# Stage seams of a fused attention, window-attention and MLP kernel: weights and tables loaded a stage ahead, statistics moved by one row with shifted-identity matmuls

## The diff under test

The raw weights, tables and masks of the window stage are loaded from the attention stage's queue (for layer one) and from the start of the MLP stage (for layer two; the second MLP stage loads the same again). The rotary tables are scaled by VectorE within the attention's period 0, or in periods 0 and 1 of the MLP stage. The MLP's weights are loaded at the start of the window stage, and `w_1` is split in its last periods. The separate blocks of constants and of statistics are gone: the statistics are moved with f32 matmuls against slices of a 128x384 array that holds an identity in its middle third, and their arithmetic, unchanged, stands at the head of the MLP block.

```diff
-        attention_stage(nc, t, m, quad, banks)
+        m["ident"] = m["shifts"][:, 128:256]
+        window = window_weights(nc, ctx)
+        attention_stage(nc, t, m, quad, banks, window)
         m["half_stats"] = sb("half_stats", [128, 2, SEQS * TILES, 6])
-        window = window_buffers(nc, ctx)
+        window_buffers(nc, ctx, window)
         mlp = mlp_buffers(nc, ctx, window)
-        constants(nc, ctx, t, window, mlp)
         with nc.Fori(0, DEPTH) as layer:
-            window_stage(nc, t, m, quad, banks, window, layer)
-            mlp_stage(nc, t, m, banks, mlp, layer, out)
-
-
...
-def constants(nc, ctx, t, window, mlp):
-
-    loaded = ctx.enter_context(nc.semaphore("const_loaded"))
-    names = ("rope", "head_sum", "mask_q", "mask_k", "head_row")
-    with nc.Block() as block:
-        @block.sync
-        def _(sp):
-            for name in names:
-                sp.dma_start(window[name][:], t["b_" + name]).then_inc(loaded, 16)
-            sp.wait_ge(loaded, 16 * len(names))
-
-        @block.vector
-        def _(dve):
-            nc.vector.memset(window["hT"][64:128, 0:1], 0.0)
-            dve.wait_ge(loaded, 16 * len(names))
-            nc.vector.memset(mlp["zeros"][:], 0.0)
-            nc.vector.memset(window["ones"][:], 1.0)
-            nc.vector.memset(window["parts"][:], 0.0)
-
-
+            window_stage(nc, t, m, quad, banks, window, mlp, layer)
+            mlp_stage(nc, t, m, banks, window, mlp, layer, out)
+
+
+def load_weights(sp, t, w, at):
+
+    for name in ("w_qk", "w_v", "w_o", "scales"):
+        dst = w[name] if name in ("w_qk", "w_v") else w[name][:]
+        sp.dma_start(dst, t["b_" + name][at]).then_inc(w["sems"]["w_in"], 16)
+
+
+def high_weights(nc, w):
+
+    for name in ("w_qk", "w_v"):
+        nc.scalar.activation(w[name + "_hi"][:], w[name], ACT.Copy).then_inc(w["sems"]["w_hi"], 1)
+
+
+def low_weights(nc, w):
+
+    for name in ("w_qk", "w_v"):
+        nc.vector.tensor_tensor(w[name + "_lo"][:], w[name], w[name + "_hi"][:].bitcast(F32),
+                                ALU.subtract).then_inc(w["sems"]["w_lo"], 1)
+
+
+def scaled_tables(nc, w, side):
+
+    for half in range(2):
+        sc = w["scales"][:, 2 * side + half:2 * side + half + 1]
+        nc.vector.tensor_scalar(w["tab_c"][:, side, half, :], w["rope"][:, side, 0, :], sc, None, ALU.mult
+                                ).then_inc(w["sems"]["tables"], 1)
+        nc.vector.tensor_scalar(w["tab_s"][:, side, half, :], w["rope"][:, side, 1, :], sc, -1.0 if half else 1.0,
+                                ALU.mult, ALU.mult).then_inc(w["sems"]["tables"], 1)
+
+
...
             for s in range(2):
                 sp.dma_start(xa[:, rows(s), :], x_tiles[s]).then_inc(x_in[s], 16)
+            load_weights(sp, t, window, 0)
+            for name in ("rope", "head_sum", "mask_q", "mask_k", "head_row"):
+                sp.dma_start(window[name][:], t["b_" + name]).then_inc(window["sems"]["const_in"], 16)
...
+            def next_weights(k):
+                if k == 0:
+                    nc.vector.memset(window["hT"][64:128, 0:1], 0.0)
+                    nc.vector.memset(window["ones"][:], 1.0)
+                    nc.vector.memset(window["parts"][:], 0.0)
+                if k in (3, 5):
+                    dve.wait_ge(window["sems"]["w_in"], 64)
+                    dve.wait_ge(window["sems"]["const_in"], 80)
+                    scaled_tables(nc, window, k // 5)
+
             def period(p, par):
                 for k in range(16):
+                    if isinstance(p, int) and p == 0:
+                        next_weights(k)
...
         def _(sp):
 
-            for name in ("w_qk", "w_v", "w_o", "scales"):
-                sp.dma_start(g[name] if name in ("w_qk", "w_v") else g[name][:], t["b_" + name][bass.ds(layer, 1)].rearrange("l p n -> p (l n)")).then_inc(s_["w_in"], 16)
+            for name in ("w_1", "w_2", "b_1", "norm"):
+                sp.dma_start(mlp[name][:], t["c_" + name][bass.ds(layer, 1)].rearrange("l p n -> p (l n)")).then_inc(mlp["sems"]["w_in"], 16)
+            sp.dma_start(mlp["b_2"][:], t["L0_ffn_b2"][bass.ds(layer, 1)].broadcast_to([128, D])).then_inc(mlp["sems"]["w_in"], 16)
 
...
             pe.wait_ge(s_["w_in"], 64 * (layer + 1))
-            pe.wait_ge(s_["w_lo"], 2 * (layer + 1))
 
...
                     pe.wait_ge(s_["hT_lo"], count(s, 1))
+                    if isinstance(s, int) and s == 0:
+                        pe.wait_ge(s_["w_lo"], 2 * (layer + 1))
...
-            dve.wait_ge(s_["w_in"], 64 * (layer + 1))
-
-            for side in range(2):
-                for half in range(2):
-                    sc = g["scales"][:, 2 * side + half:2 * side + half + 1]
-                    nc.vector.tensor_scalar(g["tab_c"][:, side, half, :], g["rope"][:, side, 0, :], sc, None,
-                                            ALU.mult).then_inc(s_["tables"], 1)
-                    nc.vector.tensor_scalar(g["tab_s"][:, side, half, :], g["rope"][:, side, 1, :], sc, -1.0 if half else 1.0,
-                                            ALU.mult, ALU.mult).then_inc(s_["tables"], 1)
-
             dve.wait_ge(s_["w_hi"], 2 * (layer + 1))
-            for name in ("w_qk", "w_v"):
-                nc.vector.tensor_tensor(g[name + "_lo"][:], g[name], g[name + "_hi"][:].bitcast(F32),
-                                        ALU.subtract).then_inc(s_["w_lo"], 1)
+            low_weights(nc, w)
             dve.wait_ge(s_["tables"], 8 * (layer + 1))
 
...
+                if isinstance(p, int) and p == SEQS:
+                    dve.wait_ge(mlp["sems"]["w_hi"], layer + 1)
+                    nc.vector.tensor_tensor(mlp["w_1_lo"], mlp["w_1"][:], mlp["w_1_hi"].bitcast(F32),
+                                            ALU.subtract).then_inc(mlp["sems"]["w_lo"], 1)
 
...
+                if isinstance(p, int) and p == SEQS:
+                    act.wait_ge(mlp["sems"]["w_in"], 80 * (layer + 1))
+                    act.wait_ge(s_["qk_mm"], count(SEQS - 1, 4, 3))
+                    nc.scalar.activation(mlp["w_1_hi"], mlp["w_1"][:], ACT.Copy).then_inc(mlp["sems"]["w_hi"], 1)
 
...
-    with nc.Block() as block:
-        @block.sync
-        def _(sp):
-            sp.wait_ge(s_["zero_stats"], layer + 1)
-            for lo, hi in ((0, 112), (112, 127)):
-                sp.dma_start(g["moved"][lo + 1:hi + 1, :, :], stats[lo:hi, 1, :, :]).then_inc(s_["stats_in"], 16)
-            odd, even = slice(1, N, 2), slice(0, N, 2)
-            sp.dma_start(g["moved"][0:1, odd, :], stats[127:128, 1, even, :]).then_inc(s_["stats_in"], 16)
-            for name in ("w_1", "w_2", "b_1", "norm"):
-                sp.dma_start(g[name][:], t["c_" + name][bass.ds(layer, 1)].rearrange("l p n -> p (l n)")).then_inc(s_["w_in"], 16)
-            sp.dma_start(g["b_2"][:], t["L0_ffn_b2"][bass.ds(layer, 1)].broadcast_to([128, D])).then_inc(s_["w_in"], 16)
-
-            sp.wait_ge(s_["rb"], 2 * (layer + 1))
-            for lo, hi in ((0, 112), (112, 127)):
-                sp.dma_start(rb_next[lo:hi], rb[lo + 1:hi + 1]).then_inc(s_["next_in"], 16)
-            sp.dma_start(rb_next[127:128, :, 0, :], rb[0:1, :, 1, :]).then_inc(s_["next_in"], 16)
-            sp.dma_start(rb_next[127:128, 1, 1, :], rb[0:1, 1, 0, :]).then_inc(s_["next_in"], 16)
-            sp.dma_start(rb_next[127:128, 0, 1, :], g["zeros"][0:1, 0:SEQS]).then_inc(s_["next_in"], 16)
-            sp.wait_ge(s_["next_in"], 80 * (layer + 1))
-            sp.sem_inc(s_["sp_held"], 1)
-            sp.wait_ge(s_["w_in"], 80 * (layer + 1))
-            sp.sem_inc(s_["sp_held"], 1)
-
-        @block.vector
-        def _(dve):
-
-            nc.vector.bn_stats(g["zero_stats"][:], g["zeros"][0:1, 0:64]).then_inc(s_["zero1"], 1)
-            dve.wait_ge(s_["zero1"], layer + 1)
-            nc.vector.tensor_copy(g["moved"][0:1, 0:N:2, :], g["zero_stats"][:].unsqueeze(1).broadcast_to([1, N // 2, 6])
-                                  ).then_inc(s_["zero_stats"], 1)
-            dve.wait_ge(s_["zero_stats"], layer + 1)
-            dve.wait_ge(s_["stats_in"], 48 * (layer + 1))
-            nc.vector.tensor_copy(stats[:, 1, :, :], g["moved"][:]).then_inc(s_["stats_set"], 1)
-            dve.wait_ge(s_["stats_set"], layer + 1)
-
...
-            dve.wait_ge(s_["w_hi"], layer + 1)
-            nc.vector.tensor_tensor(g["w_1_lo"], g["w_1"][:], g["w_1_hi"].bitcast(F32), ALU.subtract).then_inc(s_["w_lo"], 1)
-
...
+            pool.wait_ge(s_["w_in"], 80 * (layer + 1))
+            pool.sem_inc(s_["pool_held"], 1)
+
...
+            load_weights(sp, t, window, 1)
+
...
+            shifts = m["shifts"]
+            next_row, last_to_first = shifts[:, 127:255], shifts[:, 255:383]
+            row_before, first_to_last = shifts[:, 129:257], shifts[:, 1:129]
+            moved = bank_s[:, 0:N * 6].rearrange("p (n e) -> p n e", e=6)
+            nc.tensor.matmul(moved, next_row, stats[:, 1, :, :], start=True, stop=False, skip_group_check=True)
```

(108 more changed lines are left out.)

29 lines of the change are left out of this document (removed).

## The computation

```python
# x: (32, 256, 128) f32
x = x + attn(layernorm(x))            # 16 heads of 8, causal, rope
x = x + ffn(layernorm(x))             # two layers, residual within:

def _layer(x, wqkv, qs, ksc, wo, lg, lb, w1, b1, w2, b2):
    h = shift_token(x)                # second half of the features from the row before
    q, k, v = split(h @ wqkv)         # 8 heads of 64
    q = l2norm(q) * qs;  k = l2norm(k) * ksc
    q, k = rotary_xpos(q, k)
    o = local_attention(q, k, v)      # windows of 64, with the window before
    x = x + o @ wo
    h = shift_token(x)
    h = (h - mean(h)) / sqrt(var(h) + 1e-5) * lg + lb
    a, g = split(h @ w1 + b1)
    return x + (a * gelu(g)) @ w2 + b2
```

## The kernel as it stood

| stretch of the span | what stands there | us |
|---|---|---|
| 0 to 13.8 | first loads, until VectorE's first instruction | 13.8 |
| 703.9 to 721.4 | attention's last z to the first projection of the first window stage | 17.5 |
| 714.5 to 716.1 | in it: ScalarE's two high halves of the weights | 1.6 |
| 716.6 to 718.5 | in it: VectorE's two low halves | 1.8 |
| 719.3 to 721.4 | in it: the first hT copies, its residual, up to the projection | 2.1 |
| 1391.0 to 1406.2 | last statistics to the first xn of the first MLP stage | 15.2 |
| 1534.6 to 1551.9 | last sum of the first MLP stage to the first projection of the second window stage | 17.4 |
| 2223.7 to 2238.8 | last statistics to the first xn of the second MLP stage | 15.1 |

### Profiler output for the unedited kernel

One profiled execution on the slowest core, in us unless ns is written; L12 is line 12 of the kernel. 1 busy time (PEld: TensorE's weight loads), 2 busy tenths in 40 slices (PEclk: granted clock), 3 DMA queues, 4 the chain that ended last, 5 costly groups with the idle time before them and its releaser, 6 DMA issues. The chain is left out here.

```text
span 2369.9 us, 79421 instructions
## 1 busy us (share of the span) xinstructions
PE 2107.0 (89%) x28672; PEld 1613.7 (68%) x28672; DVE 1602.5 (68%) x3857; ACT 1197.6 (51%) x2449; POOL 942.2 (40%) x1551
## 2 busy tenths in 40 slices
PE   5988888888865999999999969859999999999699
PEld 3555555555534777777777759847777777777598
DVE  3677777777734777777777738646777777777386
ACT  1566666666632444444444438624444444444386
POOL 1455555555533333333333205433333333333055
PEclk7899999999956999999999989969999999999899
DMA  3000000000001111111111101111111111111011
GB/s 109 2 1 0 0 0 0 0 0 0 1 15 35 29 28 27 27 27 27 27 27 27 28 16 36 45 28 29 28 27 27 27 27 27 27 27 28 16 34 38
DMA packets 68751, 54.30 MB, mean 23 GB/s; under 512 B 7684, under 2 KB 66992, under 8 KB 68528
## 3 DMA queue, kind: packets, MB, share of 16 engines
q1 hardware_dynamic: 68656, 53.04, 9.2%
HBM read 10.54 MB, written 8.39 MB: 8 GB/s over the span
## 5 line engine op out<-in xcount | busy, mean ns | idle before, releaser
L795 POOL TENSOR_TENSOR b_unit<-b_rot_c,b_rot_s 128x256 f32<-128x256 f32 x512 | 387.7, 778 | 811.6 <-DVE b_rot_s L1076 509.5
L559 DVE TENSOR_REDUCE a_row_max<-quad 128x2 f32<-128x256 f32 (+1 forms) x512 | 261.0, 551 | 110.2 <-PE quad L415 107.2
L1075 DVE TENSOR_TENSOR b_rot_c<-bank,b_tab_c 128x512 f32<-128x512 f32 x256 | 176.6, 690 | 228.4 <-ACT b_sq_all L1185 221.0
L281 POOL TENSOR_SCALAR_AFFINE_SELECT a_probs<-a_probs 128x256 f32<-128x256 f32 x512 | 196.8, 409 | 267.7 <-ACT a_probs L676 266.0
L676 ACT ACTIVATE a_probs<-quad 128x768 f32<-128x768 f32 x256 | 207.7, 811 | 174.1 <-PE quad L427 152.8
L1185 ACT ACTIVATE b_sq_all<-bank 128x512 f32<-128x512 f32 x256 | 152.5, 596 | 267.0 <-PE bank L846 267.0
L1039 DVE TENSOR_REDUCE b_row_max<-quad 128x4 f32<-128x512 f32 (+1 forms) x256 | 198.8, 819 | 105.5 <-PE quad L895 105.5
L1166 ACT ACTIVATE b_probs<-quad 128x1280 f32<-128x1280 f32 x128 | 158.7, 1240 | 177.9 <-PE quad L925 177.9
L844 PE MATMUL bank<-b_hT_hi,b_w_qk_hi 128*128 128x256 f32 x512 | 175.3, 342 | 34.1 <-DVE b_rot_s L1076 25.9
L1076 DVE TENSOR_TENSOR b_rot_s<-bank,b_tab_s 128x512 f32<-128x512 f32 x256 | 174.2, 680 | 0.0
L1092 DVE TENSOR_TENSOR b_heads<-b_unit,b_rep 128x512 f32<-128x512 f32 x256 | 164.2, 683 | 0.0
(11 more groups left out here) (173 smaller groups left out, 5680.3 us busy)
## 6 DMA issues: line engine op xcount, KB each, us to landing
b_rep<-b_rn SPq DMA_DIRECT2D x256, 128.0 KB, 2.6
out<-c_res SPq DMA_DIRECT2D x64, 128.0 KB, 1.8
xa<-L_attn_x_dram SPq DMA_DIRECT2D x32, 128.0 KB, 2.1
a_sel_raw<-a_sel_dram SPq DMA_DIRECT2D x1, 1024.0 KB, 8.3
b_sq_all<-b_w_qk_dram SPq DMA_DIRECT2D x2, 512.0 KB, 3.7
c_w<-c_w_dram SPq DMA_DIRECT2D x2, 342.0 KB, 3.1
b_rope<-b_rope_dram SPq DMA_DIRECT2D x1, 512.0 KB, 3.3
b_sq_all<-b_w_v_dram SPq DMA_DIRECT2D x2, 256.0 KB, 4.2
```

What stands on the lines that cost most here:

```text
L281: nc.gpsimd.affine_select(out=diag, in_=diag, pattern=[[0, 2], [1, 128]], compare_op=ALU.is_ge, fill=0.0, base=0, channel_multiplier=-1).t ...
L559: nc.vector.tensor_reduce(row_maxs[par][:, i, h:h + 2], pair_s[:, :, cols], AX.X, ALU.max).then_inc(max_set, 1)
L795: nc.gpsimd.tensor_tensor(g["unit"][u][:, half, :], g["rot_c"][u % 2][:, half, :], g["rot_s"][u % 2][:, 1 - half, :], ALU.add).then_inc(s_ ...
L1075: nc.vector.tensor_tensor(g["rot_c"][u % 2][:], src, g["tab_c"][:, u % 2], ALU.mult).then_inc(s_["rot"], 1)
```

## Expected

TensorE was taken to limit the steady periods, with gains only where it stands still. The seams' 33.4 us less, with 0.7 and about 2.5 us given back, led to 2337 us, range 2331 to 2344.

## Measured

Run time went down by 1.2%.

The changed kernel took 2338.75 us, the median of four runs (2336.09 to 2340.28), against 2366.27 us before (2364.01 to 2370.98): a ratio of 0.9879 with a 95% interval of 0.9864 to 0.9894, or 27.5 us less. The profiled execution took 2340.28 us; its span is 2338.7 us, 31.2 less than that of before. The two profiled executions lie 31.2 us apart (2371.49 and 2340.28) where the medians lie 27.5 apart, as the one of before lay 5.2 us above its median and the one of after 1.5.

What follows compares the result with a forecast made beforehand.

Steps and rivals of the forecast that it cites:

- attention to window stage: Seam after the attention: without the constants' and weights' loads, the projection starts near 709.3 instead of 721.39, 12 us less.
- window to MLP stage: Seam into the MLP stage: DMA copies and w_1 load go; first xn 7.4 us earlier, 14.9 over two layers.
- MLP to second window stage: Seam after the first MLP stage: loads, tables, splits ran ahead, late table-set load stays; projection 6.5 us earlier.
- the hT residual: Seam after the attention: the three hT copies and this residual stay on the chain, about 2.1 us together.
- 1.2 and 1: MLP seam: 1.2 us of logarithm, exponential and product; 1 us to move scale and offset's 224 columns with their copy.
- The give-back: Costs set against the gain: 0.7 us at the start for the larger identity, about 2.5 us for the table products.
- The way to slower: Weights' 1.8 MB or new layout stretch attention and window periods by 2%: some 40 us, near 2375; slower 0.02.

## Afterwards

### Why the prediction was right

**The main cause.** The four seams between stages, where TensorE had stood idle waiting for loads and row moves by DMA, fell from 65.2 to 33.5 us in the traces, and that is all of the gain: 31.7 us there, while all the rest together grew by 0.5 (31.2 less for the span; 27.5 us less between the medians, 2366.27 and 2338.75). The steady periods were not touched: from the window stage's first exponentials to its last statistics it took 621.66 us in both stages of both kernels.

**The way it was reckoned held.** The prediction took the idle stretch at each seam, kept what the next stage still needs in series, and dropped the loads and DMA moves. Its four terms against what was measured: attention to window stage 12 us, measured 11.6; window to MLP stage 7.4 twice, measured 6.9 twice; MLP to second window stage 6.5, measured 6.2. Each was a little too large. At both seams into a window stage the hT residual on GpSimd was put beside VectorE's subtraction for nothing; it took 1.25 us instead of 0.73. At the MLP seams the move of scale and offset was put at 1 us and took 2.03.

**Two sizes at the MLP seam.** The prediction's terms there (1.5 for the statistics' move, 3.4 for their arithmetic, 1.2 and 1) add up to 7.1 us, while it put the first xn 7.7 us after the last statistics: 0.6 us of it no term names. Measured were 1.57, 3.55, 1.10 and 2.03, 8.25 in all. Both moves were estimated from a row of 0.26 us for 128 columns. That row holds eight recorded matmuls for four of the program, so one took 0.52 us there, at a granted clock of 0.50, which is 1.2 GHz. That the 1.5 us came out is luck: at 0.52 us per 128 columns an estimate for the statistics' 576 columns is 2.34 us at 1.2 GHz, but they ran at 2.4 GHz and took 1.21. TensorE then stood idle for 4.74 us, and at the move of scale and offset the clock was at 1.2 GHz. Windows of the two moves in the kernel after (busy us and instructions of TensorE, its weight loads, VectorE, ScalarE, GpSimd; then the granted TensorE clock as a share of 2.4 GHz, the DMA share, GB/s):

```profile
1381.00:1382.40 1.40, 1.21 (x4) 0.68 (x4) 0.06 (x1) 1.28 (x1) 0.00 (x0) 1.00 0.27 47
1387.00:1388.60 1.60, 1.49 (x6) 1.36 (x6) 0.03 (x1) 0.00 (x0) 0.00 (x0) 0.50 0.00 0
```

For the 224 columns of scale and offset the same estimate is 0.91 us; they took 1.49. The pairs were of 128, 64 and 32 columns, and the weight loads of the second and third pair began 0.38 and 0.43 us after those of the pair before: fewer columns did not bring the next pair sooner.

**What each part is worth.** With one part undone at a time, and the block of tables on top of late window weights:

| undone | seam(s) | longer by, us |
|---|---|---|
| row moves by matmul | two into the MLP stage | 5.0 and 5.0 (3.3 and 2.9 with the MLP stages behind, which were shorter in that trace) |
| MLP weights ahead | the same two | 3.0 and 3.3 |
| window weights and tables ahead | two into the window stage | 4.5 and 4.0 (2.2 at the second in another run) |
| raw tables in the attention's queue | after the attention | 5.3 |

At the MLP seams the two parts sum to 8.2 us of a gain of 6.9, because the load and the moves had run beside each other: before, with both in place, the logarithm began at 1400.03 where the arithmetic had ended at 1398.63. Against the kernel before, the loads ahead with the moves still by DMA gained 1.9 us at each of these seams, and the matmul moves with the load still late 3.9 and 3.6. So the moves by matmul are the larger part there, and neither would have given the whole alone. At the window seams late weights and the block of tables together account for 9.8 us of 11.6 after the attention, and late weights alone for 4.0 or 2.2 of 6.2 after the MLP stage. The 1.8 us left after the attention are the order in which TensorE waits. Before, its first transposes waited for VectorE's low halves, as this row shows:

```profile
718.59 0.68 PE L834 MATMUL bank<-ident,b_z_in 128*128 128x128 f32 x2 [18.32 <-DVE b_w_v_lo L1032]
```

From the start of the high halves to the projection it took 6.87 us there. With the weights loaded late again, but the transposes free of the low halves, it took 4.65 us at both seams, 2.2 less. Against that, the block and the loads took 0.4 us more after the attention than before the change. This wait was not put back alone.

**A guess made before these runs fell.** It held that early weights would be the small part: about 1 us at each MLP seam and at the second window seam. The loads took longer at these places than the 5.1 us of the first seam: with the MLP weights late the split began 7.0 us after the first load was issued, with the next window weights behind them in the queue (5.04 in the kernel before, without those). With the window weights late the high halves began 7.5 us after the first issue behind the MLP stage in one run and 5.7 in another, and 7.55 in the kernel before.

**The give-back did not come.** The prediction gave back 0.7 us at the start for the larger identity and 2.5 us for the table products. VectorE's first instruction came at 13.51 us against 13.83 before; the MLP stages, with the products in their first periods, grew by 0.2 and 0.1 us; the attention was 0.8 us shorter. The prediction had VectorE busy for 16 of 20 us in the MLP stage, as it is in the middle. In the first 9 us from the first xn, where the products stand, it was busy for 3.85 us before and 6.92 after, and TensorE for 5.93 in both: the products filled idle time.

In the place of the 3.2 us stands another term that the prediction did not have: the first 50 us of a window stage, from its first projection to its first exponentials, took 50.14 us after and 47.95 before in the first window stage, and 48.95 and 50.14 in the second. Windows of 4 us of the kernel before, then of the kernel after, both from 24 us after the first projection of the first window stage (columns as above):

```profile
745.39:749.39 4.00, 3.13 (x31) 2.26 (x27) 3.08 (x6) 1.71 (x4) 1.43 (x2) 0.93 0.00 0
749.39:753.39 4.00, 2.38 (x25) 1.63 (x25) 2.21 (x5) 1.47 (x4) 1.43 (x2) 1.00 0.01 4
753.39:757.39 4.00, 3.29 (x50) 2.17 (x42) 2.51 (x5) 1.02 (x4) 2.10 (x3) 1.00 0.14 26
```

```profile
732.97:736.97 4.00, 4.00 (x31) 2.93 (x27) 2.39 (x5) 0.68 (x2) 1.41 (x2) 0.64 0.00 0
736.97:740.97 4.00, 1.96 (x8) 1.75 (x8) 2.19 (x4) 1.26 (x4) 1.41 (x2) 0.79 0.00 0
740.97:744.97 4.00, 4.00 (x54) 2.19 (x53) 1.72 (x3) 2.22 (x5) 1.64 (x3) 0.78 0.02 4
```

The same work met the clock's rise from 1.2 to 2.4 GHz later after the change (0.64 against 0.93 in the first of these windows), and then a fall: 1.00 in 736 to 738 us and 0.50 in 740 to 742, after 2 us in which TensorE was busy for 0.79. No cost of the change shows in it: in the six traces of this study this stretch took between 47.95 and 50.36 us, and the changed kernel and the one with row moves by DMA, whose window stages are the same, gave 50.14 and 48.95, and 50.13 and 49.94, in the two stages.

**Part of the closeness is luck.** The seams gained 1.7 us less than the 33.4 forecast, and the rest cost 2.7 us less than the 3.2 given back. These two errors stand against each other in the total, and runs of one kernel lie up to 7 us apart (2364.01 to 2370.98 before). That the forecast of 2337 lies within 2 us of the measured 2338.75 says less than the four seams do.

**The way to slower** would have been a stretch of the attention and window periods by the added loads. The attention took 703.07 us against 703.86, and the steady stretch of the window stage was the same to the hundredth.

**What stays open** is why the attention took from 698.5 to 704.3 us in the six traces. They differ there in the loads in its queue and in a few memsets and eight table products on VectorE. The clock goes with its length. In the changed kernel and in the one with late window weights, 50 to 100 us, same columns as above:

```profile
50.00:100.00 50.00, 45.87 (x356) 27.95 (x356) 31.21 (x81) 24.03 (x52) 19.15 (x38) 0.73 0.03 10
```

```profile
50.00:100.00 50.00, 45.18 (x399) 27.78 (x399) 32.57 (x84) 24.91 (x55) 20.10 (x41) 0.84 0.01 4
```

The second, whose attention ended 4.5 us earlier, had done 399 matmuls there against 356, at a granted clock of 0.84 against 0.73. Three more traces had 353 to 364 matmuls there at 0.70 to 0.73, and an attention of 702.7 to 703.9 us; one of them, with the block of tables, had neither the loads nor the products, so these do not explain the 4.5 us. The trace with row moves by DMA does not fit as it stands: 351 matmuls and 704.3 us, at a clock shown as 1.00; but its record of the clock begins only at 81.7 us, that of the others at 21.6 to 22.5. What let the clock rise earlier in one run is not known, and no run varied it. These 5 us are of the size of the scatter between runs of one kernel, so single parts of 3 to 8 us are read here from the seams, which, where no load ends them, agree to 0.2 us between traces with the same code, and not from the medians.

### What to carry to other kernels

At a seam between two stages, list what the next stage needs in series, and move every load, and every arithmetic that only depends on loads, into the stage before, where it takes idle time of engines that are not the limit: here putting such loads back lengthened the seams by 2.2 to 5.3 us each, and with them ahead the MLP stages grew by 0.2 and 0.1 us. Where a few columns must move by one partition, a matmul with a slice of a shifted identity and a copy took 1.57 and 2.03 us against 4.24 and 4.57 by DMA. Its cost did not follow the columns: 576 columns in two matmuls took 1.21 us at 2.4 GHz, 224 in three 1.49 us at 1.2 GHz, after TensorE had stood idle. So when estimating a matmul at a seam, look up the granted clock of the row you reckon from, and count how many records one matmul leaves. Where two waits had run beside each other, putting one back costs nearly all of its length, so the single prices sum to more than the gain (8.2 against 6.9 us): read them at the seam and do not add them up.

### What the runs showed of the hardware

- GpSimd's subtraction of 128x256 f32 took 0.73 us before, alone; 1.25 us where VectorE's subtraction of 0.69 us started 0.02 us ahead of it; and 1.73 us with two such VectorE operations running into it. VectorE's table product, 0.35 us elsewhere, took 0.82 beside GpSimd's subtraction (at 1395.05). The Trainium skill, page "SBUF — State Buffer", section "SBUF: two separate sides", says that the two share a pair of ports under an exclusive lock: a GpSimd operation and a VectorE operation in a two-port mode, or with two SBUF inputs where GpSimd's reads SBUF, do not run side by side, and the one that starts first has it for its whole instruction. These rows agree with such a wait: both times GpSimd's subtraction ended 0.58 us after the last of VectorE's (708.84 and 708.26; 708.75 and 708.17). That the first to start goes first they do not show: the subtraction of 1.73 us is recorded from 707.02, and yet it ended after a VectorE operation that began at 707.49.
- ScalarE's table-set load took 1.28 us at each seam, and the next activation began 0.02 us after its end (703.52 and 704.82). The Trainium skill, page "ScalarE: Activation LUTs", section "What ACT_TABLE_LOAD costs", puts the load at about 1.283 us, which agrees, and adds 1.38 us of drain to every switch; ScalarE was idle before these loads, and no run here shows that part.
- At the return of the loop over layers ScalarE's first instruction came 2.85 us after GpSimd's (1520.41 and 1523.26), with nothing in the trace that it waited for; at the seam after the attention it came 0.11 us ahead of GpSimd's. That is 2.85 of the 11.12 us left at that seam.
- Three pairs of f32 matmuls of 128, 64 and 32 columns, at the granted clock of 1.2 GHz, began at 1387.04, 1387.63 and 1387.95 and ended at 1388.53; their recorded times of 0.80, 0.53 and 0.58 us overlap. Two pairs of 384 and 192 columns, at 2.4 GHz, began at 1381.09 and 1381.81 and ended at 1382.30.
